# Field products of the setup in slots 1 to 5 of batch 0, the count product behind layer 3, two result buffers for one, one full layer buffer for two

## What was changed

The second group of loads keeps two tensors; `field` and `norm` become a fourth group, issued behind the first weight splits. Of the field's chain, the condition product, `wog` and `fp` stay in the setup; `fpT`, `gg`, `field` and `fa` move from slots -12 to -9 to slots 1 to 5 of batch 0. VectorE subtracts the low half of batch 0's x, which GpSimd did, and one of its two memsets and the second weight split change places. The full layer buffer `hf` is single, and ScalarE waits for GpSimd to have read the same quarter of the tile before it; the freed places lead to other places for the weights of the setup. The result `y` and its row numbers have two buffers; the wait for the result DMA of the tile two before stands on VectorE (for the buffer) and on GpSimd (ahead of the last quarter of layer 2, so that two adds into the output never overlap). The count product of the last batch stands behind layer 3 of tile 6 instead of ahead of layer 2 of tile 7, and the exponentials of the last batch's gates one tile later.

```diff
-SECOND_LOADS = ("small", "cond", "field", "norm")
+SECOND_LOADS = ("small", "cond")
+FOURTH_LOADS = ("field", "norm")
-SETUP_PLAN = {-27: ["cond"], -18: ["wog"], -17: ["fp"], -12: ["fpT", "gg"], -11: ["field"], -9: ["fa"]}
+SETUP_PLAN = {-27: ["cond"], -18: ["wog"], -17: ["fp"], 1: ["fpT"], 2: ["gg"], 3: ["field"], 5: ["fa"]}
...
-    hf = [sb(f"hf{i}", [P, 2, MT, TS]) for i in range(2)]
+    hf = [sb(f"hf{i}", [P, MT, TS]) for i in range(2)]
-    y = sb("y", [P, SUB, E])
+    y = sb("y", [P, 2, SUB, E])
-    y_dest = sb("y_dest", [P, SUB], I32)
+    y_dest = sb("y_dest", [P, 2, SUB], I32)
...
-        def take_hidden(which, i, par):
+        def take_hidden(which, i, par, nth=None):                        # GpSimd
...
                 if which == 1 and m == MT - 2 and not (isinstance(i, int) and i == 0):
                     pool.wait_ge(y_done, i)
+                    after(pool, y_out[par], (nth - 1) * 16 * SUB)
...
-            if at == 5 and 0 <= b + 2 < B:
+            if at == 5 and 0 < b + 2 < B:
                 split_x(b + 2)
...
             if now != 0:
-                scatter_result()
+                scatter_result(1 - par)
...
             elif what in ("wog", "gg"):                                   # TensorE
+                pe.wait_ge(fourth_in, 16 * len(FOURTH_LOADS))
...
             elif what == "fp":
+                pe.wait_ge(fourth_in, 16 * len(FOURTH_LOADS))
...
-            if now in (0, 3, 7):
+            if now in (0, 3):
                 for t in tail_tasks(now):
                     product(t)
             hidden(1, i, par, rank_of(i))
...
                 final(i - 1, 1 - par, rank_of(i - 1))
-            if now in (1, 2):
+            if now in (1, 2, 7):
                 for t in tail_tasks(now):
                     product(t)
...
-                if not (isinstance(i, int) and i < 2):                    # ScalarE
-                    act.wait_ge(lo[which], (i - 1) * MT)
+                if not (isinstance(i, int) and i < 1):
+                    act.wait_ge(lo[which], (i - 1) * MT + m + 1)
...
+        load(SECOND_LOADS, second_in)
         split_x(0)
         split_weights("wq")
         split_weights("wk")
+        load(FOURTH_LOADS, fourth_in)
...
+            elif now == 6:
+                weigh(B - 1)
             take_hidden(1, i, par, r)
-            if now == 5:
-                weigh(B - 1)
...
-            after(dve, y_out, i * 16 * SUB)                               # VectorE
+            after(dve, y_out[par], (nth - 1) * 16 * SUB)
...
-        for half in range(2):
+        def set_units(half):
             r = slice(half * ROW_HALF + HW, (half + 1) * ROW_HALF)
             V.memset(k[r, :, :, :].bitcast(F32), UNIT_PAIR).then_inc(ones_set, 1)
+
+        set_units(0)
+        dve.wait_ge(x_hi, 1)
+        V.tensor_tensor(x_low[:, 0, :, :], xT[:, :, :], x_high[:, 0, :, :], ALU.subtract).then_inc(x_lo, 1)
         split_weights("wq")
+        split_weights("wk")
...
-        split_weights("wk")
+        set_units(1)
```

More of the change, by code:

```diff
@@ L287, in model @@
     ones, z, ez = carve(x_words, E, [P, P]), carve(x_words, E + P, [P, TT, H]), carve(x_words, E + P + TT * H, [P, TT, H])
-    y_words = y[:, :, :].rearrange("p s e -> p (s e)")
+    y_words = y[:, :, :, :].rearrange("p r s e -> p (r s e)")
     fp, sq = carve(y_words, 0, [B, E]), carve(y_words, E, [B, E])
@@ L292, in model @@
     shift = carve(b3_words[:, S + E + VW:S + E + VW + S].bitcast(F16), 0, [G, 2, S])
-    hf_words = [a[:, :, :, :].rearrange("p r m n -> p (r m n)") for a in hf]
+    pr_words = room(4, 6).bitcast(F32)
     hh_words = hh[1][:, :, :, :].rearrange("p r m n -> p (r m n)").bitcast(F32)
@@ L296, in model @@
     wox = sb("wox", [P, ET, E + NX])
-    hl_words = hl[0][:, :, :, :].rearrange("p r m n -> p (r m n)").bitcast(F32)
+    hl_words = [a[:, :, :, :].rearrange("p r m n -> p (r m n)").bitcast(F32) for a in hl]
     small = sb("small", INPUTS["small"])
     w = {n: carve(region_, at, SHAPES[n]) for region_, at, n in (
-        (hf_words[0], 0, "wq"), (hf_words[0], ET * E, "wk"), (hf_words[1], 0, "pe"), (x_words, 0, "bo"))}
+        (pr_words, 0, "wq"), (pr_words, ET * E, "wk"), (hl_words[1], 0, "pe"), (x_words, 0, "bo"))}
     w.update(wo=wox[:, :, 0:E], bv=bvx[:, 0:E], b3=b3)
-    for name, words, at in (("small", small, 0), ("cond", hl_words, 0), ("norm", hh_words, 0),
-                            ("coh", hf_words[0], 2 * ET * E), ("field", hf_words[1], ET * S)):
+    for name, words, at in (("small", small, 0), ("cond", hl_words[0], 0), ("norm", hh_words, 0),
+                            ("coh", pr_words, 2 * ET * E), ("field", pr_words, 4 * ET * E)):
         w[name] = carve(words, at, INPUTS[name])
@@ L351, in model @@
     x_in, xr_in = sem("x_in"), sem("xr_in")
-    first_in, second_in, third_in = sem("first_in"), sem("second_in"), sem("third_in")
+    first_in, second_in, third_in, fourth_in = (sem(n + "_in") for n in ("first", "second", "third", "fourth"))
     w_high, w_low, wg_set, wgr_set, boc_set = sem("w_high"), sem("w_low"), sem("wg_set"), sem("wgr_set"), sem("boc_set")
@@ L380, in model @@
     lo = [sem(f"lo{i}") for i in range(2)]
-    y_made, y_done, y_out = sem("y_made"), sem("y_done"), sem("y_out")
+    y_made, y_done, y_out = sem("y_made"), sem("y_done"), [sem("y_out0"), sem("y_out1")]
     tag_in = [sem(f"tag_in{i}") for i in range(2)]
@@ L668, in scatter @@
                                         in_=rows[:, t, :], in_offset=None).then_inc(scattered, 16)
-        def take_hidden(which, i, par):
+        def take_hidden(which, i, par, nth=None):
             for m in range(MT):
                 pool.wait_ge(hi[which], i * MT + m + 1)
-                nc.gpsimd.tensor_tensor(hl[which][:, par, m, :], hf[which][:, par, m, :], hh[which][:, par, m, :],
+                nc.gpsimd.tensor_tensor(hl[which][:, par, m, :], hf[which][:, m, :], hh[which][:, par, m, :],
                                         ALU.subtract).then_inc(lo[which], 1)
@@ L676, in take_hidden, with scatter_result @@
                     pool.wait_ge(y_done, i)
-        def scatter_result():
+                    after(pool, y_out[par], (nth - 1) * 16 * SUB)
+        def scatter_result(par):
             for s in range(SUB):
-                pool.indirect_dma_start(out=out, out_offset=bass.IndirectOffsetOnAxis(ap=y_dest[:, s:s + 1], axis=0),
-                                        in_=y[:, s, :], in_offset=None, compute_op=ALU.add).then_inc(y_out, 16)
+                pool.indirect_dma_start(out=out, out_offset=bass.IndirectOffsetOnAxis(ap=y_dest[:, par, s:s + 1], axis=0),
+                                        in_=y[:, par, s, :], in_offset=None, compute_op=ALU.add).then_inc(y_out[par], 16)
         nc.gpsimd.memset(ones[:, :], 1.0).then_inc(cleared, 1)
@@ L755, in body @@
                 lower_logits(B - 1)
-            take_hidden(1, i, par)
+            take_hidden(1, i, par, nth)
             if now == 1:
@@ L781, in _ @@
         pool.wait_ge(y_done, TILES_MAX)
-        scatter_result()
-        pool.wait_ge(y_out, 16 * SUB * TILES_MAX)
+        pool.wait_ge(y_out[TILES_MAX % 2], 16 * SUB * (TILES_MAX // 2))
+        scatter_result((TILES_MAX - 1) % 2)
+        for par in range(2):
+            pool.wait_ge(y_out[par], 16 * SUB * ((TILES_MAX + 1 - par) // 2))
         pool.wait_ge(scattered, 16 * 2 * TT * B)
@@ L1158, in take_hidden @@
                 act.wait_ge(made[which], i * MT + m // 2 * 2 + 2)
-                if not (isinstance(i, int) and i < 2):
-                    act.wait_ge(lo[which], (i - 1) * MT)
-                nc.scalar.activation(hf[which][:, par, m, :], layer[which][m // 2][:, m % 2 * TS:(m % 2 + 1) * TS],
+                if not (isinstance(i, int) and i < 1):
+                    act.wait_ge(lo[which], (i - 1) * MT + m + 1)
+                nc.scalar.activation(hf[which][:, m, :], layer[which][m // 2][:, m % 2 * TS:(m % 2 + 1) * TS],
                                      ACT.Relu, bias=bias[which][:, bass.ds(e, 1), m], scale=1.0 / WSCALE)\
@@ L1165, in take_hidden, with load @@
                     split_quarter(splits, m // 2 + 2 * which)
-        for n in SECOND_LOADS:
-            act.dma_start(w[n][tuple(slice(None) for _ in w[n].shape)], dram[n]).then_inc(second_in, 16)
+        def load(names, done):
+            for n in names:
+                act.dma_start(w[n][tuple(slice(None) for _ in w[n].shape)], dram[n]).then_inc(done, 16)
+        load(SECOND_LOADS, second_in)
         split_x(0)
@@ L1457, in take_hidden @@
                     dve.wait_ge(made[which + 1], (i - 1) * (MT if which == 0 else 1))
-                nc.vector.tensor_copy(hh[which][:, par, m, :], hf[which][:, par, m, :]).then_inc(hi[which], 1)
+                nc.vector.tensor_copy(hh[which][:, par, m, :], hf[which][:, m, :]).then_inc(hi[which], 1)
                 if splits is not None and m % 2 == 1:
@@ L1464, in take_final @@
             dve.wait_ge(made[2], i + 1)
-            after(dve, y_out, i * 16 * SUB)
```

(15 more changed lines are left out.)

## The computation

```python
# layer 0: attention of 16 heads, mixed with a "field" that depends on the batch's condition alone
coh = sigmoid(tanh(concat(x, c) @ Wc1.T + bc1) @ Wc2.T + bc2)
mod = attn * coh;  mod = mod / (mod.sum(-1) + 1e-08)
fp = layernorm(relu(c @ We1.T + be1) @ We2.T + be2)          # one row for each batch
fa = softmax(fp @ pe.T)                                      # the field, 512 numbers for each batch
mod = (1 - fi) * mod + fi * fa
x = x + (mod @ v) @ Wout.T + bout
# layer 1: 8 experts, the two best of each row
gate = softmax(rms_w * x * rsqrt(mean(x * x) + EPS) @ wg_W + wg_b + (c @ gg_W + gg_b))
h1 = relu(x @ W1 + b1); h2 = relu(h1 @ W2 + b2); out_e = h2 @ W3 + b3
x = x + sum over the two best experts of gate * out_e
```

## Where the time went without the edit

| what | before |
|---|---|
| median of three runs | 1051.11 us (1050.6 to 1054.79) |
| profiled execution's own time | 1046.03 us |
| its span in the profile | 1044.0 us |
| mean granted TensorE clock | 0.955 of full speed |
| TensorE busy | 943.9 us (90%) |
| VectorE busy | 732.9 us (70%) |
| GpSimd busy | 618.6 us (59%) |
| ScalarE busy | 547.1 us (52%) |
| stack reads (`arena<-parts_dram`, 128 KB), median from issue to landing | 6.9 us |

### Profiler output for the unedited kernel

One profiled execution on the slowest core, in us unless ns is written; L12 is line 12 of the kernel. 1 busy time (PEld: TensorE's weight loads), 2 busy tenths in 40 slices (PEclk: granted clock), 3 DMA queues, 4 the chain that ended last, 5 costly groups with the idle time before them and its releaser, 6 DMA issues.

```text
span 1044.0 us, 24472 instructions
## 1 busy us (share of the span) xinstructions
PE 943.9 (90%) x7142; PEld 574.9 (55%) x7143; DVE 732.9 (70%) x1546; ACT 547.1 (52%) x1129; POOL 618.6 (59%) x762
## 2 busy tenths in 40 slices
PE   4689999999999999997886899499999999999992
PEld 2332333333333343332223788388889889898892
DVE  5478889887878878789874786377656565565652
ACT  3137777777758777675675545133333333333330
POOL 4224345556564554624146487569887878878774
PEclk9789999999989999899878999799999999999997
DMA  5516171624417162351264567523232323323232
GB/s 188 101 42 102 42 122 59 87 81 100 107 64 122 58 89 62 86 80 44 82 211 146 204 188 227 170 50 70 55 63 42 62 41 53 50 42 62 41 47 26
DMA packets 74623, 93.10 MB, mean 89 GB/s; under 512 B 17384, under 2 KB 67176, under 8 KB 72240
## 3 DMA queue, kind: packets, MB, share of 16 engines
q1 hardware_dynamic: 59856, 71.98, 28.2%
q0 software_dynamic: 14304, 19.15, 10.9%
q10 hardware_dynamic: 384, 0.97, 0.2%
HBM read 60.21 MB, written 38.68 MB: 95 GB/s over the span
## 4 chain that ended last, share of the span: by engine, by line
PE 68%; DVE 10%; POOL 7%; ACT 5%; issue 5%; DMA 3%; SPq 1%; another core or an unknown queue 0%; ACTq 0%; DVEq 0%; POOLq 0%
PE bank L991 26%; PE bank L822 8%; PE bank L1005 8%; PE bank L876 8%; PE bank L809 6%; DVE mx L1234 4%; PE bank L798 3%; ACT arena L1129 3%; POOL xs L667 2%; PE bank L950 2%; PE bank L882 2%; PE bank L965 2%; POOL out L680 2%; DVE arena L1494 1%; DMA x_tile<-xs 1%
## 5 line engine op out<-in xcount | busy, mean ns | idle before, releaser
L1234 DVE TENSOR_REDUCE mx<-bank 128x1 f32<-128x512 f32 x512 | 326.4, 683 | 59.9 <-PE bank L798 56.3
L1129 ACT ACTIVATE arena<-bank 128x512 f32<-128x512 f32 x512 | 278.0, 597 | 84.0 <-PE bank L809 81.1
L673 POOL TENSOR_TENSOR hl<-hf,hh 128x256 f16<-128x256 f32 x316 | 241.4, 1135 | 90.0 <-DVE y_dest L1475 66.4
L1161 ACT ACTIVATE hf<-bank,small 128x256 f32<-128x256 f32 x316 | 132.3, 471 | 270.8 <-PE bank L991 259.5
L1458 DVE CAST hh<-hf 128x256 f16<-128x256 f32 x316 | 149.6, 496 | 117.8 <-ACT hf L1161 111.1
L991 PE MATMUL bank<-hh,arena 128*128 128x256 f16 x1248 | 211.5, 276 | 1.2 <-POOL hl L673 0.7
L798 PE MATMUL bank<-arena 48*128 48x512 f16 x512 | 170.8, 394 | 13.8 <-DVE mx L1234 12.6
L809 PE MATMUL bank<-arena 49*128 49x512 f16 x512 | 168.7, 396 | 15.7 <-ACT arena L1129 10.7
L991 PE MATMUL bank<-hl,arena 128*128 128x256 f16 x624 | 172.2, 276 | 0.0
L822 PE MATMUL bank<-arena 128*17 128x512 f32 x1024 | 141.9, 627 | 1.3 <-issue 1.3
L680 POOL DMA_INDIRECT out<-y,y_dest x78 | 124.1, 1591 | 22.2 <-issue 17.8
(11 more groups left out here) (216 smaller groups left out, 1059.5 us busy)
## 6 DMA issues: line engine op xcount, KB each, us to landing
raw<-in_we SPq DMA_DIRECT2D x16, 1024.0 KB
arena<-parts_dram SPq DMA_DIRECT2D x84, 128.0 KB, 6.9
x_tile<-xs SPq DMA_DIRECT2D x41, 256.0 KB
parts_dram<-arena SPq DMA_DIRECT2D x64, 128.0 KB, 1.8
xs<-in_pads SPq DMA_DIRECT2D x8, 816.0 KB, 7.2
arena<-in_xT SPq DMA_DIRECT2D x8, 512.0 KB, 4.6
arena<-in_x SPq DMA_DIRECT2D x8, 512.0 KB, 6.0
out<-rows SPq DMA_DIRECT2D x8, 512.0 KB, 5.3
```

The lines of the kernel that those rows point to most:

```text
L673: nc.gpsimd.tensor_tensor(hl[which][:, par, m, :], hf[which][:, par, m, :], hh[which][:, par, m, :], ALU.subtract).then_inc(lo[which], 1)
L1129: nc.scalar.activation(pr[:, s % TT, n, :], b_bank[no % B_RING][:, :], ACT.Exp, scale=SCALE).then_inc(b_read, 1)
L1161: nc.scalar.activation(hf[which][:, par, m, :], layer[which][m // 2][:, m % 2 * TS:(m % 2 + 1) * TS], ACT.Relu, bias=bias[which][:, bass.d ...
L1234: V.tensor_reduce(mx[:, g % 2, s % TT, c:c + 1], a_bank[no % A_RING][:, :], X, ALU.max).then_inc(a_read, 1)
```

## Measured

The edit saved 3.0% of the run time.

| what | before | after |
|---|---|---|
| median, ten runs each | 1050.85 us (1045.91 to 1055.37) | 1018.54 us (1014.32 to 1025.59) |
| ratio of the times | | 0.970 (95% interval 0.967 to 0.973) |
| profiled execution's own time | 1046.03 us | 1026.25 us |
| its span, mean granted clock | 1044.0 us, 0.955 | 1024.2 us, 0.954 |
| first exponential of batch 0 | 66.79 us | 54.63 us |

The change is 32.3 us faster; I had forecast 11, with 1031 us as the lower bound. The times in the table are starts and ends of single instructions in the two traces; "result n ready" is the end of the instruction that writes `y_dest`, the row numbers of the nth tile counted from 0.

The account below looks back on a forecast made before the run. The prediction took TensorE, idle in the setup and among the early tiles, as the limit where the change acts. Setup -4 us and tiles -7 us summed to -11 us: 1040 us, 8 times in 10 between 1031 and 1049.

Parts of the forecast that it names:

- -4 us for the setup: Setup: first score 12 us earlier, less about 8 us for moved field products, net about -4 us.
- -7 us for the early tiles: Early tiles: of 13.85 us of idle TensorE, half is taken back, -7 us.
- nothing changes behind them: From 700 us on TensorE is full, so two `y` and one `hf` change nothing there.
- The step that sized the moved products: Slots 1 to 5: `gg` and `field` cost 3.58 us each, about 8 us with the two small ones.
- The start of the scores: Setup: the first score product could start near 36 us instead of 48.02, 12 us earlier.
- 3 us for earlier loads: Setup: fewer early loads and VectorE subtracting x bring everything some 3 us forward.
- the landing: Setup: the stack reads land a median 6.9 us after their issue, about 39 us before the change.
- my own sum: Setup: the first score's 12 us gain less about 8 us of moved products, net about -4 us.
- Halving the tiles' gain: Early tiles: GpSimd still waits for the DMA before the next add; half of 13.85 us counted, -7 us.
- The rival that I named: Slots 1 to 5 and first tiles: some 10 us of stalls, no tile gain, about 1057 us; slower by over 0.5%: 0.08.

## Review

### Why the prediction was wrong

I forecast -4 us for the setup and -7 us for the early tiles. Right were the direction and the two places, TensorE's idle time in the setup and among the early tiles, and that nothing changes behind them (result 9 to the end took 324.2 us before and 323.9 after). Wrong was the size, 11 us for 32, and in both places the error went the same way.

**The main cause.** The setup's half of the change alone gave 13.1 us (ratio 0.987, 0.983 to 0.990), the tiles' half alone 7.6 us by medians, or 0.989 (0.984 to 0.995) by the ratio. The product of the ratios is 0.976, what the whole change gave when it was timed a second time (0.976, 0.970 to 0.982); the first time it gave 0.970 (0.967 to 0.973), within what these intervals allow. No other single edit that was timed gave as much as one line: with the four field products alone moved behind the first scores, the kernel went from 1049.07 to 1038.19 us (0.991, 0.987 to 0.995), and the first score started at 34.60 us where it had been 48.02. TensorE works through its products in order and had stood behind VectorE's normalization and softmax of the field, as the two waits in brackets show; now it comes to the first score and waits for the stacks alone.

```profile
32.98 0.38 PE L925 MATMUL bank<-small,y 8*128 8x8 f32 x2 [5.34 <-DVE y L1282]
...
42.78 0.59 PE L931 MATMUL bank<-small,raw 8*128 8x8 f32 x4 [2.40 <-DVE raw L1289]
```

**The step that sized the moved products failed.** I took 3.58 us each for `gg` and `field` from a stretch in which the granted clock was 0.74 and 0.73, and charged them, 8 us with the small ones, to slots at the full rate. There they took 1.85 and 1.88 us. The rows of the single matmuls show it (median ns in the middle: lowest, median, highest), before:

```profile
L918 PE MATMUL bank<-hl,hh x16: 357/357/378, 33.3 to 36.5; 64*128 64x8 f32 x16
...
L928 PE MATMUL bank<-hf,fpT x4: 1020/1061/1061, 36.8 to 39.3; 128*8 128x512 f32 x4
```

and after:

```profile
L924 PE MATMUL bank<-hl,hh x16: 170/253/253, 66.5 to 68.1; 64*128 64x8 f32 x16
...
L934 PE MATMUL bank<-hl,fpT x4: 592/592/597, 71.2 to 72.5; 128*8 128x512 f32 x4
```

The four moved products cost 4.4 us, not 8: 1.85 + 1.88 + 0.29 + 0.41, by the timeline.

**The start of the scores was forecast at 36 us and came at 31.6.** I had added up half of the issuing of the stack reads, their landing and 3 us for earlier loads. The 3 us were right (3.6 us at the first score, by the run with the products moved alone against that with the whole setup part). What failed was the landing: I took a median of 6.9 us from the reads of 128 KB, but batch 0's reads are of 64 KB and land in 3.3, by a row of their own in the table of DMA issues of before:

```profile
arena<-parts_dram SPq DMA_DIRECT2D x24, 64.0 KB, 3.3
```

With these two terms as measured my own sum gives 16.4 - 4.4 = 12 us for the setup, against the 13.1 that its half gave alone.

**What was not in my sum: the clock while the head start is worked off.** In the traces the head start of 16.4 us at the first score is 12.2 at the first exponential and 6.3 at batch 1. After the change the granted clock was 0.60 and 0.61 from 39 to 65 us (0.73 and 0.93 before), the lower of TensorE's two levels (1.2 of 2.4 GHz) for most of it, and six products of a projection that stood in a row at 49.57 us in 1.40 us before took 2.67 us at 33.39 us. TensorE had been waiting around that fall: it was busy 8.62 of the 13 us from 26 to 39 us, where the clock was 0.74 on the mean. The Trainium skill, "TensorE: Matmul & The Clock Gate", Part 1, says that an idle engine is put on the half rate and that activity releases it. The trace agrees on the fall, by the numbers just given, but the release came late. TensorE was busy 11.66 and 12.70 of 13 us at 0.60 and 0.61, and the full rate came back in the stretch from 65 to 80 us (1.00). From the first score to the first exponential it took 23.0 us after and 18.8 before. Batch 0's first eight slots took 33.6 us after against 27.8 before, of which the moved products are 4.4 us and the coherence product at the half rate 1.5 (3.52 us for 2.03). That the early start brought the low clock on is not shown: the next paragraph has executions without the early start and with a clock as low.

**The traced execution before was a favourable one, and I took its setup for the usual.** Its setup up to batch 1 took 122.1 us; in the three runs that change the tiles alone and leave the setup's order as it was, it took 126.0 to 127.0 us, with a granted clock of 0.83 over the first 100 us instead of 0.90 (0.86 and 0.85 in the two traces of the whole change). Against those the whole change gains some 10 us there (115.8 and 116.3 us in its two traces), not 6. So my net of -4 us for the setup should have been -10 to -13.

**Halving the tiles' gain failed.** I counted 13.85 us of idle TensorE and took back half, because GpSimd still waits for the result DMA before the next add. The stretch from result 2 to result 9 (the third to the tenth tile) went from 94.22 to 82.29 us, which is 11.9 us instead of 7, and to 81.55 with the tiles' half alone. GpSimd's new waits are 4.9 us in two; TensorE has layer 2 of the next tile to work on meanwhile. Both edits were needed: with the count moved alone the stretch took 90.20 us, since VectorE stood 16.9 us for the DMA; with the two result buffers and the single `hf` alone 88.32 us, since TensorE stood 4.2 us for the marks that the count product needs. Each takes away what the other leaves standing.

I also had not charged the stillness with a clock. Standing still from 655 us on cost before more than the idle time: the lower level followed, and 48 products that take 5.24 us in the steady tiles took 7.58. The same stretch of time before and after, and the two groups of products in the chain of waits before:

```profile
655.00:672.00 17.00, 4.88 (x43) 4.20 (x43) 6.51 (x28) 2.17 (x5) 11.58 (x15) 0.76 0.54 147
```

```profile
655.00:672.00 17.00, 14.34 (x117) 11.74 (x115) 11.23 (x23) 4.02 (x10) 13.07 (x19) 0.90 0.63 159
```

```profile
673.01 7.58 PE bank L991 x48
...
686.27 5.24 PE bank L991 x48
```

TensorE had been busy 4.88 of the 17 us from 655 to 672 us. After, it was busy 14.34 of the same 17, and the clock 1.00 from 672 to 700 us where it was 0.90. Two runs that change the setup alone and leave the tiles as before repeat it: TensorE was busy 4.07 and 5.30 of the 17 us from 645 to 662 us, at a clock of 0.68 and 0.75.

**The rival that I named** was some 10 us of stalls in slots 1 to 5, where the field now stands, and a single `hf` that ties ScalarE to GpSimd. The stalls did not come: TensorE was busy 12.70 of the 13 us from 52 to 65 and 14.12 of the 15 from 65 to 80. The tie is there (9.3 us of ScalarE's waits for GpSimd's reads of `hf` from 600 to 700 us), but TensorE lost nothing visible by it: it was busy 57.34 of the 60 us from 640 to 700.

**What stays open.** The corrected terms, 12 us for the setup and 12 for the tiles, make 24 of the 32 us of the first timing. The mean granted clock was higher with the change (0.936 to 0.955 in 28 executions before on two chips, 0.954 to 0.971 in 16 of after). One place is shown, the stretch behind the count; where the rest of the 32 us lies, and whether it is the clock's, is not shown. Two `y` and the single `hf` were never timed apart, nor were the earlier loads and VectorE's new order.

### What to carry to other kernels

An engine that works in order stands at the first product whose input is late, so a chain that is needed only slots later should not stand ahead of work that is ready: one line that moved four products was worth 0.9%. A product's price is to be read at the clock of the place where it will stand, and a transfer's at its own size. Where two waits stand in series at one place (here the result DMA and the marks), taking away one shows a third or a half (4.0 and 5.9 of 12.7 us), so both are to be taken before the gain is judged.

### What the runs showed of the hardware

VectorE's subtraction of two inputs from SBUF was slow while GpSimd subtracted at the same time. Before (timeline; the last row is the second split of the same size, with GpSimd idle):

```profile
10.65 2.12 POOL L571 TENSOR_TENSOR arena<-arena 128x1024 f16<-128x1024 f32 x1 [0.32 <-ACT arena L1077]
...
11.11 2.20 DVE L1445 SCALAR_TENSOR_TENSOR raw<-hf,raw 128x512 f16<-128x512 f32 x1 [0.97 <-ACT raw L1070]
...
14.86 0.68 DVE L1445 SCALAR_TENSOR_TENSOR raw<-hf,raw 128x512 f16<-128x512 f32 x1
```

and after, with VectorE doing both in turn:

```profile
7.74 1.23 DVE L1513 TENSOR_TENSOR arena<-arena 128x1024 f16<-128x1024 f32 x1 [1.98 <-ACT arena L1083]
8.88 1.29 DVE L1455 SCALAR_TENSOR_TENSOR raw<-arena,raw 128x512 f16<-128x512 f32 x2
```

One weight split took 2.20 us beside GpSimd's work and 0.68 without it, two together 1.29 us after, and VectorE's own subtraction of x took 1.23 us where GpSimd's took 2.12. The Trainium skill, "GPSIMD Engine Reference", Specifications, says that GpSimd shares its SBUF interfaces with VectorE and that VectorE's instructions with two inputs from SBUF contend with it. The trace agrees, 2.20 us against 0.68.

A small instruction of VectorE was held as well: in the normalization for which TensorE waited before, one on 8x1 took 1.97 us beside GpSimd's subtraction and ended with it, where the same line took 0.15 us just behind:

```profile
29.10 2.13 POOL L571 TENSOR_TENSOR arena<-arena 128x1024 f16<-128x1024 f32 x1 [0.23 <-ACT arena L1077]
29.27 1.97 DVE L1243 SCALAR_TENSOR_TENSOR st<-st 8x1 f32<-8x1 f32 x1
...
31.64 0.15 DVE L1243 SCALAR_TENSOR_TENSOR st<-st 8x1 f32<-8x1 f32 x1
```
